# Similarities over 128 rows instead of 96 or 99, and unread products among the row sums

## The chip, the cores and the metric

The kernel runs on all 8 NeuronCores of one Trainium2 chip. Each core takes two of the sixteen images; the cores don't talk to each other. The metric is the device time in microseconds of the slowest core, as the median of the runs shown (lower is better).

## What is computed

The reference is a chain of three residual blocks over images of 56 x 56 places (3136 tokens) with 32 channels. The first is a shifted-window attention, the last a small mixture of experts. The change lies in the second, an attention of all tokens of an image with themselves, which is computed in 2 images for each core:

```python
xn  = x / max(norm(x), 1e-12)                  # x: 3136 tokens x 32 channels, normed
sim = einsum('bnd,bmd->bnm', xn, xn) / 0.5     # 3136 x 3136, symmetric
sim = softmax(sim, -1)
sim = sim + softmax(sim, -2)                   # a second softmax, over the first
y   = x - 0.1 * einsum('bnm,bmd->bnd', sim, x)
out = layernorm(y) * ln_weight + ln_bias
```

## The kernel before

Three stages follow each other on every core: `window_attention` (from 0 to about 103 us), `token_attention` (from about 106 to about 421 us) and `experts`. Each is a block of its own, with a barrier between them.

**Operands.** The 3136 tokens of an image are 25 tiles, 24 of 128 tokens and one of 64. Each token's unit vector is split into three half-precision parts, which are laid under each other: `left[i]` and `right[i]` (one of each for each image, allocated in `program`, L1735) hold 3 x 32 = 96 rows (`K_S`) by 3200 columns in 16 bits, so that one product over 96 rows is a similarity in nearly full precision. Three more rows (96 to 98, `K_P = K_S + 3` = 99 in all) carry the logarithm of each column's sum: in `left` they are the constant `XSCALE`, written by GpSimd in the window stage (L291), in `right` they are three parts of the logarithm, which SyncE's queue brings there later by DMA (`send_sums`, L1036).

**Jobs.** Everything that TensorE computes of similarities in `token_attention` is a list of jobs (`JOBS`, L847), written out by hand. Each job fills one of three (later two, then three) PSUM buffers in a ring, `ring_of(j)`. ScalarE takes the jobs in the same order and writes an exponential of each to SBUF.

- "s" jobs (L1064 to L1066) are for the row sums. As the matrix is symmetric only its upper part is computed: tile t covers columns 128 t to 3136, in 1 to 4 groups of at most 960 columns. That makes 54 jobs for an image (`S_GROUPS`), 26 of them in tiles 0 to 7 and 28 in tiles 8 to 24, with 40,000 columns in all, 18,496 of them in the last 28. A job is one or two products over `K_S` = 96 rows. ScalarE writes the exponential and the sum of its rows (`sums_group`, L1255); VectorE adds the part right of the diagonal to `e_sum` (`add_later`, L1004), from whose columns TensorE later forms column sums with products of one column (`column_sums`, L1083). There are 8 buffers between ScalarE and VectorE, so ScalarE can be at most 8 adds ahead.
- One "r" job for each image (L1074) turns the logarithms of the sums into rows.
- "p" jobs (L1067 to L1071) are for the probabilities: 100 for each image, 4 for each tile, of 784 columns each over `K_P` = 99 rows. ScalarE's exponential of a "p" job (`probabilities`, L1263) is the probability.

The order is: all "s" jobs of image 0, all of image 1 (with the "r" job of image 0 after the first 12), then the "p" jobs of both images. Column sums that are not done by then are put between the later jobs. After the four "p" jobs of a tile, VectorE squares and adds it into `wid` (`widen`, L1374, one instruction of 3136 columns for each of the 50 tiles), and TensorE multiplies it in 32-bit products with the tokens (`mix`, L1105: 8 products over 128 rows, each for 32 columns of the array) one tile later, and `wid` in 16-bit products (`mix_wide`, L1121) some tiles later. The first `widen` comes behind the last `add_later` in VectorE's order.

TensorE's order in the loop at L1172 to L1200 is job, then column sums or `mix`. A job waits only until ScalarE has emptied its buffer of the ring.

The few lines that the change touches:

```python
similar(in_banks(bank, rows_of(t), w), a, t, K_S, c0, w).then_inc(job_mm, 1)      # L1066, "s"
similar(bank[0:rows_of(t), :, 0:CH], i, t, K_P, b * GR, GR).then_inc(job_mm, 1)   # L1071, "p"
pool.memset(left[u][K_S:K_P, :], XSCALE).then_inc(scale_set, 1)                   # L291
```

The PSUM tensor `ps_y` (2 banks) is no part of the ring in the "s" jobs. Its second bank holds image 0's column sums; its first bank holds nothing until image 0's first `mix`.

Of the kernel before, what the change touches and what calls it, by code (L numbers as in the profile page):

```python
# [6 lines left out]
F16 = mybir.dt.float16  # L7
# [10 lines left out]
IMAGES = BATCH // CORES  # L18
# [22 lines left out]
XSCALE = 1024.0  # L41
# [92 lines left out]
def window_attention(nc, d, res):  # L134

    with ExitStack() as ctx:
# [3 lines left out]
        left, right = res["left"], res["right"]  # L140
# [85 lines left out]
        scale_set = sem("a_scale_set")  # L226
# [39 lines left out]
        def _(pool):  # L266
# [14 lines left out]
            for u in range(UNITS - 1):  # L281
                if u == UNITS - QUARTERS_ROW:
                    pool.wait_ge(ld_late, 16 * 6)
                    pool.tensor_tensor(centred[:], ident, const["block"], ALU.subtract).then_inc(centred_set, 1)
                pool.wait_ge(max_done, u + 1)
                s = prob[:, u % 2].rearrange("p w h k -> p (w h) k")
                pool.tensor_tensor(s, s, peak[:, u % 2, :, None].broadcast_to([P2, NWIN * 2, L]), ALU.subtract).then_inc(sub_done, 1)  # L287
                if u < IMAGES:

                    pool.wait_ge(sub_done, u + 1)  # L290
                    pool.memset(left[u][K_S:K_P, :], XSCALE).then_inc(scale_set, 1)  # L291
                    pool.wait_ge(scale_set, u + 1)

            r, columns = HROWS - SHIFT, ((0, HW - SHIFT, SHIFT), (HW - SHIFT, HW, 0))
# [342 lines left out]
        @block.vector  # L637
        def _(dve):

            dve.wait_ge(ld_x, 16)  # L640
            flat = x_cm[:].rearrange("p i j -> p (i j)")
            for g in range(XG):
# [99 lines left out]
            for u in range(UNITS + 2):  # L742
                n, b = divmod(u, QUARTERS_ROW)
# [9 lines left out]
            rows = ps_s[:, 1, 0:SHIFT * HW].rearrange("p (r c) -> p r c", c=HW)  # L753
# [38 lines left out]
            for i in range(IMAGES):  # L792
                for k, (t0, t1) in enumerate(PC):
                    dve.wait_ge(right_mm, len(PC) * i + k + 1)
                    n0, n1 = 128 * t0, min(128 * t1, N)
# [22 lines left out]
CH = N // 8  # L818
GR = 2 * CH
NGR = N // GR  # L820
K_S = 3 * C
K_P = K_S + 3
BANK = 512
NP = TILES * 128

# [14 lines left out]
COL_LAG, COL_SHARE = 10, 3  # L840
COL_END, COL_OUT = 5, 7
R_AT = 12
P_BUFS, W_BUFS, Z_SETS = 3, 8, 3

JOBS = [("s", 0, s) for s in range(NS)] + [("s", 1, s) for s in range(R_AT)] + [("r", 0, 0)] + [("s", 1, s) for s in range(R_AT, NS)]  # L847
for _q in range(TILES * NGR):
# [10 lines left out]
def ring_of(j):  # L859
    if j < SECOND:  # L860
        return j % 3
    return (j - SECOND) % 2 if j < LATE_RING else (0, 1, 3)[(j - LATE_RING) % 3]
# [23 lines left out]
def rows_of(t):  # L886
    return 128 if t < TILES - 1 else TAIL
# [28 lines left out]
def token_attention(nc, d, res):  # L916

    with ExitStack() as ctx:
# [3 lines left out]
        left, right, u_sc, centred = res["left"], res["right"], res["u"], res["centred"]  # L922
# [37 lines left out]
        ps_y = ctx.enter_context(nc.psum_tensor("b_ps_y", [128, 2, BANK], F32))  # L960
# [12 lines left out]
        job_mm, job_out = sem("b_job_mm"), sem("b_job_out")  # L973
# [17 lines left out]
        def in_banks(bank, m, w):  # L991

            return bank[0:m, 0:1, 0:w] if w <= BANK else bank[0:m, :, 0:w // 2]
# [37 lines left out]
        @block.sync  # L1031
        def _(sp):
            def send_sums(i):
                sp.wait_ge(job_out, job_done("r", i, 0))
                for a in range(3):
                    sp.dma_start(right[i][K_S + a:K_S + a + 1, :], r_row[a * TILES:(a + 1) * TILES, :]).then_inc(r_st, 16)  # L1036

            for i in range(IMAGES):
                send_sums(i)

        @block.tensor
        def _(pe):
            def similar(out, i, t, rows, n0, w):

                m = rows_of(t)
                for a in range(out.shape[1]):
                    h = w // out.shape[1]
                    end = pe.matmul(out[:, a, :], left[i][0:rows, t * 128:t * 128 + m],  # L1048
                                    right[i][0:rows, n0 + a * h:n0 + (a + 1) * h], start=True, stop=True)
                return end  # L1050

            def free_ring(j):

                if before_in_ring(j) is not None:
                    pe.wait_ge(job_out, before_in_ring(j) + 1)
                if j == LATE_RING + 2:
                    pe.wait_ge(y_ev, MIXED)

            def run(j):

                kind, a, b = JOBS[j]
                bank = ring[ring_of(j)]
                free_ring(j)
                if kind == "s":  # L1064
                    t, _, c0, w = S_GROUPS[b]
                    similar(in_banks(bank, rows_of(t), w), a, t, K_S, c0, w).then_inc(job_mm, 1)  # L1066
                elif kind == "p":  # L1067
                    i, t = divmod(a, TILES)
                    if t == 0 and b == 0:
                        pe.wait_ge(r_st, 48 * (i + 1))  # L1070
                    similar(bank[0:rows_of(t), :, 0:CH], i, t, K_P, b * GR, GR).then_inc(job_mm, 1)  # L1071
                else:
                    pe.wait_ge(rp, a + 1)
                    pe.transpose(bank[:, 0].bitcast(F16)[0:3 * TILES, 0:128], r_parts[:].rearrange("p a t -> p (a t)"), ident16[:]).then_inc(job_mm, 1)  # L1074
# [166 lines left out]
        def _(act):  # L1241
# [77 lines left out]
            for j, (kind, a, b) in enumerate(JOBS):  # L1319
                if (kind, a, b) == ("s", 1, R_AT - 4):  # L1320
                    column_sums(0)
                if (kind, a, b) == ("s", 1, R_AT - 2):
                    log_sums(0)
# [35 lines left out]
        def _(dve):  # L1359
# [52 lines left out]
            for k, s in enumerate(ADDS):  # L1412
                add_later(dve, 1, s)
                if s == R_AT - 5:
                    add_sums(dve, 0)
                if s == R_AT - 3:
                    split_sums(dve, 0)
# [299 lines left out]
def program(nc, d):  # L1717
    with ExitStack() as ctx:
        sb = lambda name, shape, dt=F32: ctx.enter_context(nc.sbuf_tensor(name, shape, dt))
        res = {"u": sb("u", [128, IMAGES, TILES, C]), "centred": sb("centred", [128, 128]),  # L1720
               "ident16": sb("ident16", [128, 128], F16)}

        for name in ("t4", "t2", "u2", "u2_t"):
            res[name] = sb(name, [128, IMAGES, COLS4])
        res["gate"] = sb("gate", [128, COLS4])
        res["best"] = sb("best", [128, 2, TOP])
        res["pack"] = sb("pack", [128, sum(PACK.values())])
        res["ident"] = unpacked(res["pack"])["ident"]

        res["late"] = sb("late_sb", [128, 2 * C + E + 1])  # L1730
        res["w1"], res["w1_b"] = sb("w1_sb", [128, E // LANES, H]), sb("w1_b_sb", [E, H])
        res["w2"], res["w2_b"] = sb("w2_sb", [H, E, C]), sb("w2_b_sb", [1, E, C])
        with ExitStack() as pairs:
            for side in ("left", "right"):
                res[side] = [pairs.enter_context(nc.sbuf_tensor(f"{side}{i}", [K_P, NP], F16)) for i in range(IMAGES)]  # L1735
            window_attention(nc, d, res)
            token_attention(nc, d, res)
        experts(nc, d, res)
# [40 lines left out]
```

## Time and profile before

| | |
|---|---|
| median of 3 runs | 445.86 us (444.98 to 447.35) |
| device time of the profiled execution | 447.19 us |
| span of its slowest core (core 3) | 445.4 us |
| spans of the eight cores | 436.6 to 445.4 us |
| TensorE busy on core 3 | 399.1 us, 90% of the span |
| VectorE, ScalarE, GpSimd busy | 368.5, 319.0, 82.9 us |
| mean granted clock of TensorE | 0.852 to 0.877 of full speed |

A granted clock of 1.00 is 2.4 GHz, one of 0.50 is 1.2 GHz. The span runs from a core's first to its last instruction. In the rows below PE is TensorE's products, PEld its weight loads, DVE is VectorE, ACT ScalarE, POOL GpSimd. What stands in brackets at a row's end is how long its engine had been idle and what it was waiting for. A product's row of the form `96*128 96x384 f16` is one over 96 rows of the array and 128 of its columns, through which 384 columns of data pass. One 32-bit product makes two rows of the trace.

### The profile page before, as it was taken

Reading aid. Unit: us, or ns where it says so; the run is one execution under the profiler, and the core shown is the slowest. Engines: PE = TensorE matmul, PEld = TensorE weight load, DVE = VectorE, ACT = ScalarE, POOL = GpSimd, SP = SyncE. Lnnn points to the kernel's source line nnn. Section 1 sums busy time; section 2 is a strip of 40 time slices with the busy share of each in tenths; the row PEclk is TensorE's granted clock in tenths of the full one; section 3 lists DMA queues with packets and bytes.
Section 4 is the critical chain, followed back from the end, with each engine's and each line's share of the span. In section 5 each row is a group of like instructions: output and inputs, shape, how many; then the busy total and the mean of one; then the engine's idle time right before and its main releaser. Section 6 shows DMA issues by size and latency. Waiting matters only on the chain. (4 is left out here: it accounts for less than half of the span.)

```text
span 445.4 us, 8940 instructions; the slowest of 8 cores (436.6 to 445.4 us)
## 1 busy us (share of the span) xinstructions
PE 399.1 (90%) x3639; PEld 198.5 (45%) x3639; DVE 368.5 (83%) x451; ACT 319.0 (72%) x572; POOL 82.9 (19%) x90
## 2 busy tenths in 40 slices
PE   6979999886999879999999999989899999999883
PEld 2757667673244634444333333333333333445360
DVE  2978999582999889996599999988799999984743
ACT  1476765576999779985588888767887777766631
POOL 1284433274300000000000312300000330312000
PEclk9899999997555555555699999999999999999986
DMA  6000000011000000000000000000000000000003
GB/s 189 1 2 3 4 3 1 1 45 32 0 1 0 1 1 3 0 2 0 1 0 1 1 2 1 0 3 2 1 1 0 1 1 1 2 0 2 0 3 74
DMA packets 3071, 4.34 MB, mean 10 GB/s; under 512 B 1123, under 2 KB 2005, under 8 KB 3030
## 3 DMA queue, kind: packets, MB, share of 16 engines
q1 hardware_dynamic: 2342, 2.81, 2.3%
q10 hardware_dynamic: 688, 0.96, 1.0%
q8 instruction: 29, 0.48, 0.4%
q14 instruction: 12, 0.10, 0.1%
HBM read 2.11 MB, written 0.82 MB: 7 GB/s over the span
## 5 line engine op out<-in xcount | busy, mean ns | idle before, releaser
L1374 DVE SCALAR_TENSOR_TENSOR b_wid<-b_prob 128x3136 f16<-128x3136 f32 (+1 forms) x50 | 173.8, 3500 | 17.4 <-ACT b_prob L1263 16.9
L1263 ACT ACTIVATE b_prob<-b_ps_p 128x784 f32<-128x784 f32 x138 | 108.6, 828 | 33.0 <-PE b_ps_p L1048 33.0
L1048 PE MATMUL b_ps_p<-right,left 99*128 99x392 f16 (+7 forms) x413 | 119.3, 403 | 12.6 <-ACT b_prob L1263 7.0
L1004 DVE TENSOR_TENSOR b_e_sum<-b_wid,b_e_sum 128x704 f32<-128x704 f32 (+11 forms) x98 | 82.5, 882 | 11.5 <-ACT b_wid L1255 6.9
L1048 PEld LDWEIGHTS b_ps_p<-right,left 99*128 99x128 f16 (+2 forms) x413 | 37.7, 115 | 71.9 <-ACT b_prob L1263 29.5
L1255 ACT ACTIVATE b_wid<-b_ps_p 128x704 f32<-128x704 f32 (+9 forms) x65 | 53.3, 866 | 1.9 <-PE b_ps_p L1048 1.2
L1048 PE MATMUL b_ps_r<-right,left 99*128 99x392 f16 (+9 forms) x137 | 48.0, 442 | 2.2 <-ACT b_prob L1263 1.8
L1105 PE MATMUL b_ps_y<-b_prob,u 128*32 128x512 f32 (+5 forms) x400 | 43.8, 535 | 0.0
L1105 PE MATMUL b_ps_r<-b_prob,u 128*32 128x512 f32 (+5 forms) x400 | 40.7, 499 | 0.0
L1263 ACT ACTIVATE b_prob<-b_ps_r 128x784 f32<-128x784 f32 (+1 forms) x34 | 28.1, 828 | 9.9 <-PE b_ps_r L1048 9.9
L1255 ACT ACTIVATE b_wid<-b_ps_r 128x768 f32<-128x768 f32 (+8 forms) x33 | 29.1, 882 | 0.5 <-PE b_ps_r L1048 0.4
L287 POOL TENSOR_TENSOR a_prob<-a_prob,a_peak 98x784 f32<-98x784 f32 x15 | 22.5, 1502 | 29.0 <-DVE a_peak L709 28.9
L1263 ACT ACTIVATE b_prob<-b_ps_y 128x784 f32<-128x784 f32 (+1 forms) x28 | 23.2, 828 | 5.5 <-PE b_ps_y L1048 5.5
L1479 POOL TENSOR_TENSOR b_z_sum<-u,b_over 128x160 f32<-128x160 f32 x2 | 1.1, 560 | 139.5 <-DVE b_over L1385 139.5
L1479 POOL TENSOR_TENSOR b_z_new<-u,b_over 128x160 f32<-128x160 f32 (+1 forms) x8 | 4.0, 506 | 117.6 <-DVE b_over L1385 117.6
L1483 POOL TENSOR_TENSOR b_z_sum<-b_z_sum,b_z_new 128x160 f32<-128x160 f32 (+1 forms) x8 | 25.5, 3186 | 0.6
L586 ACT COPY a_prob_t<-a_ps_t 98x784 f32<-98x784 f32 x16 | 13.0, 814 | 17.3 <-PE a_ps_t L401 17.3
L1048 PEld LDWEIGHTS b_ps_r<-right,left 96*128 96x128 f16 (+3 forms) x137 | 12.1, 113 | 28.7 <-ACT b_wid L1255 14.6
L1105 PEld LDWEIGHTS b_ps_y<-b_prob,u 128*32 128x32 f32 (+1 forms) x400 | 10.8, 114 | 25.7 <-issue 24.4
L1105 PEld LDWEIGHTS b_ps_r<-b_prob,u 128*32 128x32 f32 (+1 forms) x400 | 10.1, 108 | 22.3 <-issue 22.3
L590 ACT ACTIVATE a_prob<-a_prob 98x784 f32<-98x784 f32 x16 | 13.7, 859 | 8.5 <-POOL a_prob L287 8.3
L706 DVE TENSOR_TENSOR a_prob<-a_ps_s,a_bias 98x784 f32<-98x784 f32 x16 | 15.5, 970 | 4.8 <-PE a_ps_s L377 4.7
(300 smaller groups left out, 586.5 us busy)
## 6 DMA issues: line engine op xcount, KB each, us to landing
a_x_cm<-x SPq DMA_DIRECT2D x1, 784.0 KB, 7.3
w_sb<-w SPq DMA_DIRECT2D x2, 256.0 KB
t<-a_x_tile SPq DMA_DIRECT2D x8, 64.0 KB, 2.0
pack<-c_pack ACTq DMA_DIRECT2D x1, 408.0 KB, 8.7
t<-a_x_tile SPq DMA_DIRECT2D x8, 32.0 KB, 1.9
out<-d_o_all SPq DMA_DIRECT2D x1, 256.0 KB, 3.2
out<-d_o_all ACTq DMA_DIRECT2D x1, 256.0 KB, 4.3
pack<-c_pack SPq DMA_DIRECT2D x1, 161.0 KB
```

The lines of the kernel that those rows point to most:

```text
L287: pool.tensor_tensor(s, s, peak[:, u % 2, :, None].broadcast_to([P2, NWIN * 2, L]), ALU.subtract).then_inc(sub_done, 1)
L586: act.copy(prob_t[:, x % 2].rearrange("p (a w) t -> p a (w t)", a=2), ps_t[0:P2, :, 0:4 * P2]).then_inc(t_done, 1)
L590: act.activation(e, e, ACT.Exp).then_inc(exp_done, 1)
L706: dve.tensor_tensor(prob[:, u % 2].rearrange("p (a w) h k -> p a w (h k)", a=HALVES), ps_s[0:P2, :, 0:2 * QWIN * P2].rearrange("p a (w t) ...
L1004: eng.tensor_tensor(total, new, total, ALU.add).then_inc(added, 1)
L1048: end = pe.matmul(out[:, a, :], left[i][0:rows, t * 128:t * 128 + m], right[i][0:rows, n0 + a * h:n0 + (a + 1) * h], start=True, stop=True)
L1105: end = pe.matmul(y_banks[i][q * C:(q + 1) * C, k, 0:w], u_sc[0:m, i, t, :], prob[n % P_BUFS][0:m, n0:n0 + w], start=t == 0, stop=False)
L1255: act.activation(out.rearrange("p (a n) -> p a n", a=src.shape[1]), src, ACT.Exp, scale=2 / XSCALE ** 2, accum_out=sums[0:m, i, t, k:k + 1 ...
L1263: act.activation(prob[n % P_BUFS][0:m, c * GR:(c + 1) * GR].rearrange("p (a n) -> p a n", a=2), ring[ring_of(JOB["p", n, c])][0:m, :, 0:CH ...
L1374: dve.scalar_tensor_tensor(wid[n % W_BUFS][0:m], p, PSCALE * C1 / C2, p, ALU.add, ALU.mult, accum_out=w_sum[0:m, n:n + 1]).then_inc(w_done, 1)
L1479: pool.tensor_tensor(out, u_sc[:, i, t0:t0 + k], over[:, tiles[0]:tiles[0] + k, None].broadcast_to([128, k, C]), ALU.mult).then_inc(zs_eac ...
L1483: pool.tensor_tensor(z_sum[:, i, 0:k], z_sum[:, i, 0:k], out, ALU.add).then_inc(zs_done, 1)
```

## The change

`left` and `right` get 128 rows instead of 99. Rows 96 to 127 of `left` are all `XSCALE`. Rows 96 to 127 of `right` are set to zero by VectorE ahead of everything else that it does (ahead of L640), and rows 96 to 98 get the logarithms by DMA later, as before. Every similarity of "s" and "p" jobs is a product over all 128 rows; those that are new add zeros. Behind each "s" job of tiles 8 to 24 (28 jobs for each image) stands one more product of 256 columns over 128 rows, written to the first bank of `ps_y`, which nobody reads. It waits for nothing and raises no semaphore.

```diff
@@ window_attention, GpSimd
-                    pool.memset(left[u][K_S:K_P, :], XSCALE).then_inc(scale_set, 1)
+                    pool.memset(left[u][K_S:128, :], XSCALE).then_inc(scale_set, 1)
@@ window_attention, VectorE
         def _(dve):
 
+            for i in range(IMAGES):
+                dve.memset(right[i][K_S:128, :], 0.0)
             dve.wait_ge(ld_x, 16)
@@ constants
-K_P = K_S + 3
+UNREAD_FROM = 8
@@ token_attention, TensorE
-            def similar(out, i, t, rows, n0, w):
+            def similar(out, i, t, n0, w):
...
-                    end = pe.matmul(out[:, a, :], left[i][0:rows, t * 128:t * 128 + m],
-                                    right[i][0:rows, n0 + a * h:n0 + (a + 1) * h], start=True, stop=True)
+                    end = pe.matmul(out[:, a, :], left[i][:, t * 128:t * 128 + m],
+                                    right[i][:, n0 + a * h:n0 + (a + 1) * h], start=True, stop=True)
...
-                    similar(in_banks(bank, rows_of(t), w), a, t, K_S, c0, w).then_inc(job_mm, 1)
+                    similar(in_banks(bank, rows_of(t), w), a, t, c0, w).then_inc(job_mm, 1)
+                    if t >= UNREAD_FROM:
+                        pe.matmul(ps_y[:, 0, 0:256], left[a][:, 0:128], right[a][:, 0:256], start=True, stop=True)
...
-                    similar(bank[0:rows_of(t), :, 0:CH], i, t, K_P, b * GR, GR).then_inc(job_mm, 1)
+                    similar(bank[0:rows_of(t), :, 0:CH], i, t, b * GR, GR).then_inc(job_mm, 1)
@@ program
-                res[side] = [pairs.enter_context(nc.sbuf_tensor(f"{side}{i}", [K_P, NP], F16)) for i in range(IMAGES)]
+                res[side] = [pairs.enter_context(nc.sbuf_tensor(f"{side}{i}", [128, NP], F16)) for i in range(IMAGES)]
```

## Rows read from the trace of the kernel before

**Rows 1.** The page: busy engines, then TensorE and its granted clock in 40 slices

```profile
PE 399.1 (90%) x3639; PEld 198.5 (45%) x3639; DVE 368.5 (83%) x451; ACT 319.0 (72%) x572; POOL 82.9 (19%) x90
...
PE   6979999886999879999999999989899999999883
...
PEclk9899999997555555555699999999999999999986
```

**Rows 2.** Spans and mean granted clock, cores 3, 5 and 6

```profile
core 3: 445.4 us, clock 0.857
...
core 5: 445.0 us, clock 0.852
core 6: 436.6 us, clock 0.877
```

**Rows 3.** Stretches of core 3: us, busy PE, PEld, DVE, ACT, POOL, then PEclk

```profile
20.00:95.00 75.00, 67.73 (x1186) 51.44 (x1185) 64.15 (x103) 45.98 (x74) 34.93 (x29) 1.00 0.02 5
...
110.00:140.00 30.00, 29.83 (x92) 10.47 (x92) 27.39 (x30) 30.00 (x74) 4.71 (x2) 0.50 0.00 0
...
170.00:195.00 25.00, 24.98 (x85) 10.72 (x83) 23.85 (x30) 24.58 (x64) 0.00 (x0) 0.50 0.00 1
...
205.00:210.00 5.00, 5.00 (x28) 2.49 (x21) 1.97 (x3) 1.26 (x3) 0.00 (x0) 0.50 0.00 0
...
220.00:225.00 5.00, 4.50 (x35) 1.50 (x36) 4.07 (x3) 4.51 (x7) 0.00 (x0) 1.00 0.00 0
```

**Rows 4.** Timeline of core 3 around the start of the sums

```profile
106.55 1.51 PE L1048 MATMUL b_ps_p<-right,left 96*128 96x416 f16 x4 [3.68 <-POOL b_col_sum L1452]
...
114.75 1.03 ACT L1255 ACTIVATE b_wid<-b_ps_p 128x960 f32<-128x960 f32 x1
...
115.69 1.04 ACT L1255 ACTIVATE b_wid<-b_ps_p 128x960 f32<-128x960 f32 x1
```

**Rows 5.** Groups of core 3 from 106 to 160 us

```profile
L1004 DVE TENSOR_TENSOR b_e_sum<-b_wid,b_e_sum 128x768 f32<-128x768 f32 (+11 forms) x53 | 44.9, 891 | 9.2 <-ACT b_wid L1255 6.9
```

**Rows 6.** Waits of VectorE from 106 to 203 us: us in total, times, longest

```profile
DVE b_e_sum L1004 <- ACT b_wid L1255: 6.9, 3, 5.0
```

**Rows 7.** VectorE of core 3 from 202 us, in order of time

```profile
202.28 3.43 DVE L1374 SCALAR_TENSOR_TENSOR b_wid<-b_prob 128x3136 f16<-128x3136 f32 x1
...
208.75 3.42 DVE L1374 SCALAR_TENSOR_TENSOR b_wid<-b_prob 128x3136 f16<-128x3136 f32 x1 [3.03 <-ACT b_prob L1263]
...
216.33 3.43 DVE L1374 SCALAR_TENSOR_TENSOR b_wid<-b_prob 128x3136 f16<-128x3136 f32 x1 [4.14 <-ACT b_prob L1263]
...
220.93 3.42 DVE L1374 SCALAR_TENSOR_TENSOR b_wid<-b_prob 128x3136 f16<-128x3136 f32 x1 [1.17 <-ACT b_prob L1263]
```

**Rows 8.** VectorE of core 5 in the same stretch

```profile
210.83 3.42 DVE L1374 SCALAR_TENSOR_TENSOR b_wid<-b_prob 128x3136 f16<-128x3136 f32 x1 [3.03 <-ACT b_prob L1263]
...
217.15 3.43 DVE L1374 SCALAR_TENSOR_TENSOR b_wid<-b_prob 128x3136 f16<-128x3136 f32 x1 [2.89 <-ACT b_prob L1263]
```

**Rows 9.** VectorE of core 6 in the same stretch

```profile
207.26 3.43 DVE L1374 SCALAR_TENSOR_TENSOR b_wid<-b_prob 128x3136 f16<-128x3136 f32 x1 [2.74 <-ACT b_prob L1263]
...
211.34 3.43 DVE L1374 SCALAR_TENSOR_TENSOR b_wid<-b_prob 128x3136 f16<-128x3136 f32 x1 [0.64 <-ACT b_prob L1263]
...
214.73 3.42 DVE L1374 SCALAR_TENSOR_TENSOR b_wid<-b_prob 128x3136 f16<-128x3136 f32 x1
```

**Rows 10.** Timeline of core 3: the products of one tile's mix, second and fourth tile

```profile
210.84 3.00 PE L1105 MATMUL b_ps_y<-b_prob,u 128*32 128x512 f32 x16
...
221.39 1.60 PE L1105 MATMUL b_ps_y<-b_prob,u 128*32 128x512 f32 x16
```

**Rows 11.** One core 6 stretch: us, busy PE, PEld, DVE, ACT, POOL, then PEclk

```profile
205.00:210.00 5.00, 5.00 (x43) 2.34 (x36) 2.74 (x1) 3.08 (x4) 0.00 (x0) 0.91 0.00 0
```

**Rows 12.** Memsets of left (L291) on core 3; durations in ns

```profile
L291 POOL MEMSET left<- x2: 2759/2759/2759, 22.6 to 27.1; 3x3200 f16 x2
```

**Rows 13.** VectorE's first instruction on core 0

```profile
6.67 1.97 DVE L643 BATCH_NORM_STATS2 a_stats<-a_x_cm 128x6 f32<-128x392 f32 x4 [6.67 <-DMA a_x_cm<-x]
```

## The prediction

> **What bounds the kernel now.** I read the page first. TensorE is the busiest engine, but its granted clock is not the same throughout: it is 2.4 GHz in most slices and 1.2 GHz in a block of about ten, from slice 11 to slice 19 [rows 1]. The second view is the list of cores: they differ by 9 us although they run the same program, and the mean clock goes with the span, 0.877 on the fastest, 0.857 and 0.852 on the two slowest [rows 2]. The third is the table of stretches. From 20 to 95 us TensorE is busy 67.7 of 75 us and has its full clock. From 110 to 195 us it is busy all the time (29.83 of 30, 24.98 of 25) and has half of it [rows 3]. So being busy does not bring the clock back here. It was lost at the barrier between the stages, where TensorE stood for 3.7 us [rows 4], and what follows are products over 96 of the array's 128 rows in 16 bits. It comes back only after the sums are over and the 32-bit products of the mix run, over 128 rows and in all four groups of 32 columns: on core 6 right after 205 us (0.91 from 205 to 210), on core 3 between 215 and 220 [rows 11, 3]. The only thing in which the long stretch at half clock differs from the products that bring the clock back is how much of the array works, and the type; in rows, 96 against 128.
>
> What does the half clock cost? In the sums, less than one would think. ScalarE takes a group of 960 columns every 0.94 us (114.75 to 115.69), for which TensorE at half clock needs 960 x 0.91 ns = 0.87 us (four products of 416 columns take 1.51 us, so 0.91 ns for a column) [rows 4]; ScalarE is busy 30.00 of 30 us [rows 3], and VectorE's adds take 44.9 of the first 54 us [rows 5]. Of VectorE's waits in the whole of the sums, 6.9 us, one of 5.0 is the start; 1.9 us are left [rows 6]. The sums are bound by ScalarE and VectorE, TensorE close behind them.
>
> After the sums it is different. A tile's mix takes 3.00 us at half clock and 1.60 at full [rows 10], and with four jobs for each tile TensorE is the bound at half clock: from 205 to 210 us it is busy 5.00 and ScalarE 1.26 [rows 3]. VectorE, which needs 3.43 us for a tile, waits 3.03, 4.14 and 1.17 us ahead of tiles 1 to 3 on core 3, 3.03 and 2.89 on core 5, 2.74 and 0.64 on core 6 [rows 7 to 9]. Once the clock is up the waits are gone (on core 6 the tile at 214.73 follows at once on the one at 211.34). This is where the cores come apart: a core whose clock rises later is later by these waits until the end.
>
> **The change, part by part.**
>
> *128 rows in the similarities.* The number of columns that pass is the same, so at either clock a product lasts as long as before: 0. Weight loads have 128 columns as before: 0. What can change is the clock. The products that brought it back covered all 128 rows; that the new rows carry zeros I take as no hindrance, as the window stage holds the full clock with constants and masks that are largely zeros. I take it that the clock rises within the first groups of image 0, may fall once at the wait ahead of the "r" job, rises again in image 1's tiles, and is full when the first probabilities are computed.
>
> The gain in the probabilities, for the core that is then last: on core 3 the waits 3.03 + 4.14 + 1.17 = 8.3 us go, on core 5 3.03 + 2.89 = 5.9 us [rows 7, 8]. What is late next is VectorE itself, at 3.43 us for a tile, with ScalarE just under it. From the third tile on both cores are as before.
>
> The gain in the sums: bounded above by what VectorE waits for, 1.9 us [rows 6], plus some small gaps; below by 0, as ScalarE could be the one that is late. TensorE's column sums and first groups of image 1, which held ScalarE up, get faster, so I take 2.0 us, near the upper end, as the small gaps go too.
>
> *The unread products.* 28 for each image, 56 in all. At 0.91 ns for a column [rows 4], 256 columns are 0.23 us at half clock and half of that, 0.12 us, at full. At full clock TensorE needs 0.43 us for 960 columns of the 0.94 that ScalarE takes, and the unread product lies behind the job that ScalarE waits for: it is hidden by ScalarE, cost 0. If that cover goes, that is at half clock, it costs up to 56 x 0.23 = 12.9 us. What it brings is that TensorE does not go quiet where groups become short. Both bounds, 0 and 12.9 us, belong to different cases and come back below. In the last groups of image 1 the product also stands ahead of the first probability job, once 0.12 us: nothing.
>
> *The fills.* GpSimd's fill of 3 rows by 3200 takes 2.76 us [rows 12]; with 32 rows it has the same number of columns for each row, so 0 more, and what waits behind it on GpSimd waits as before. VectorE's two new fills stand ahead of its wait for x. The only fill of this size that the trace has is GpSimd's, so 2 x 2.76 = 5.5 us as the nearest bound; VectorE's first instruction is at 6.67 us on core 0, until when it waits for the DMA of x [rows 13]. They are hidden, with about 1 us to spare; below, nothing. If VectorE were half as fast as GpSimd it would cost 4.4 us on the path; I take 0. No DMA is added or moved, on SyncE's queue or another.
>
> **Sum.** Slowest core of the profile before: core 3, 445.4 us. After: core 3 at 445.4 - 8.3 - 2.0 = 435.1, core 5 at 445.0 - 5.9 - 2.0 = 437.1 us. Core 5, which gets to its first probabilities latest, is the last one: the slowest core gains 445.4 - 437.1 = 8.3 us. The profiled execution took 447.19 us, 1.3 above the median of 445.86. So 447.19 - 8.3 = 438.9 for that execution, and 445.86 - 8.3 = 437.6 for the median. For the first two tiles, in which column sums of image 1 and ScalarE may still hold VectorE for a few tenths, I add 0.4: **438.0 us**.
>
> The Trainium skill, in "TensorE: Matmul & The Clock Gate", Part 1, says that the gate goes by how busy TensorE has been of late, and that sustained work releases it. The stretch from 110 to 195 us speaks against it as it stands: busy throughout, and 1.2 GHz throughout [rows 3]. By that rule taken as it stands, 128 rows would change nothing of the clock, and the sum would be that of the first rival.
>
> **The rivals.**
>
> *The clock stays low in the sums (rows of zeros, or rows at all, don't count) and the unread products are paid.* For it: TensorE busy throughout at half clock, so what decides is not known for certain, and the type of the products differs as well as the rows. Against it: the stretch with the full clock has zeros too. Place: behind each of the 56 jobs from tile 8 on, where TensorE at half clock has hardly anything left (24.98 of 25 us busy from 170 to 195 [rows 3]). Price: 12.9 us, less what TensorE has left beside ScalarE, 0.94 - 0.87 = 0.07 us for a job, 56 x 0.07 = 3.9: 12.9 - 3.9 = 9.0 us, so 445.86 + 9 = 455. It decides as soon as the clock is low for more than about half of the 56 jobs. This is also the time that the rule above would give.
>
> *The clock rises only with the probabilities.* 99 rows become 128 there too, and the products follow each other closely. Then the sums pay 9.0 us and the waits of the first tiles are saved, 8.3 us on core 3: 446.5, no change.
>
> *It rises in the sums but doesn't hold*: at the wait ahead of the "r" job, in tiles 0 to 7 of image 1, which have no unread product, and in the last, short groups. Then part of the 56 products are paid and the first one or two tiles of probabilities still run at half clock. Half the gain: 442.
>
> *The gain is hidden elsewhere*: VectorE or ScalarE is the bound by itself in the first tiles. That ends between 438 and 442, and I count it in the forecast's range.
>
> **How the numbers follow.** Forecast (clock up through most of the sums and at the first probabilities): 0.72, from 434 (all cores as core 3, and 1 us more in the sums) to 441. Doesn't hold: 0.12, 442. Rises only with the probabilities: 0.08, 446.5. Stays low, or VectorE's fills are late: 0.08, 455. The range is 434 to 444: it leaves out the last two cases and little of the first two. A measurement of this kernel can tell about 0.5%, 2.2 us, from no change. Faster by over that (below 443.6): all of the forecast and nearly all of the second, 0.82. Within it: 0.09. Slower: 0.09.
>
> **What would show it.** In the profile after: PEclk at 9 or 10 tenths in slices 11 to 19, at most one or two dips; rows of 128x... in the similarities, with half the duration of those before; ScalarE still busy nearly throughout the sums; the adds end some 2 us earlier, near 200 us on core 3; and the first four squares of VectorE (L1374) follow each other at 3.4 us with no wait over 1 us. The spans of the cores come closer together, within about 4 us instead of 9. The forecast is wrong if the clock is still 0.50 in the 120s to 140s, if VectorE still waits over 2 us ahead of tiles 1 to 3, or if the adds end at the same time or later.

## The result, and the profile after

The changed kernel takes 439.28 us in the median (438.45 to 440.44), beside 446.45 us for the kernel before on the same chips. The ratio is 0.9847, with a 95% interval of 0.9813 to 0.9880: faster by 1.5%. I had forecast 438.0 us, with 434 to 444 as the range. In some executions, whatever the kernel, one die shows a lower granted clock and a longer time; the ratios here and below leave these out, the medians do not.

The page of the slowest core: busy engines, then TensorE and its granted clock in 40 slices.

```profile
PE 374.7 (86%) x3695; PEld 188.3 (43%) x3695; DVE 371.1 (85%) x453; ACT 318.9 (73%) x572; POOL 82.9 (19%) x90
...
PE   6979999886688777889999999989899999999883
...
PEclk9899999998969968999999999999899999999998
```

Beside [rows 1] the block of fives in slices 11 to 19 is gone; what is left are three short dips, to 6 and 8 tenths. TensorE does more (56 products more) and is busy 24 us less. The list of cores, as in [rows 2]:

```profile
core 3: 437.0 us, clock 0.962
...
core 5: 434.8 us, clock 0.965
core 6: 433.1 us, clock 0.958
```

The eight cores now lie within 4 us, before within 9. The stretches of core 3 (us, busy PE, PEld, DVE, ACT, POOL, then PEclk), as in [rows 3]:

```profile
106.00:110.00 4.00, 3.16 (x10) 1.00 (x10) 0.51 (x3) 2.19 (x5) 3.11 (x19) 0.57 0.02 6
110.00:140.00 30.00, 23.59 (x107) 9.32 (x105) 27.09 (x30) 30.00 (x75) 4.90 (x3) 0.89 0.00 0
140.00:170.00 30.00, 22.41 (x107) 11.62 (x107) 26.18 (x40) 25.05 (x69) 0.00 (x0) 0.83 0.01 2
170.00:195.00 25.00, 20.14 (x111) 8.57 (x110) 23.85 (x29) 25.00 (x65) 0.00 (x0) 1.00 0.00 1
...
205.00:210.00 5.00, 4.75 (x39) 1.85 (x41) 5.00 (x5) 4.10 (x6) 0.00 (x0) 1.00 0.00 0
```

The clock is lost at the barrier as before, and is back within the first groups of the sums. From 170 to 195 us TensorE is busy 20.14 of 25 us, less than before, and has its full clock. VectorE is busy 23.85 us there in both kernels, to the hundredth. That is the first sign that the sums have gained nothing. The timeline of core 3, first ScalarE where the sums begin, then VectorE's squares, shows it (as in [rows 7]):

```profile
107.81 0.86 ACT L1259 ACTIVATE b_e_sum<-b_ps_p 128x832 f32<-128x832 f32 x1 [4.37 <-PE b_ps_p L1050]
```

```profile
202.55 3.43 DVE L1378 SCALAR_TENSOR_TENSOR b_wid<-b_prob 128x3136 f16<-128x3136 f32 x1
...
205.90 3.42 DVE L1378 SCALAR_TENSOR_TENSOR b_wid<-b_prob 128x3136 f16<-128x3136 f32 x1
...
209.25 3.42 DVE L1378 SCALAR_TENSOR_TENSOR b_wid<-b_prob 128x3136 f16<-128x3136 f32 x1
...
212.59 3.42 DVE L1378 SCALAR_TENSOR_TENSOR b_wid<-b_prob 128x3136 f16<-128x3136 f32 x1
...
308.88 3.42 DVE L1378 SCALAR_TENSOR_TENSOR b_wid<-b_prob 128x3136 f16<-128x3136 f32 x1 [0.70 <-ACT b_prob L1267]
...
315.78 3.43 DVE L1378 SCALAR_TENSOR_TENSOR b_wid<-b_prob 128x3136 f16<-128x3136 f32 x1 [3.47 <-ACT b_prob L1267]
```

The clock of core 3 ahead of that last wait (a stretch with the same columns as above):

```profile
310.00:315.00 5.00, 4.23 (x22) 1.20 (x23) 2.31 (x2) 3.02 (x7) 0.00 (x0) 0.66 0.00 0
```

I divide each core's span into five parts by such rows. For core 3: until the first exponential of the sums (107.52 us before, 107.81 after: +0.3); from there to the first square, "the sums" (94.76 and 94.74: 0.0); first to fourth square (18.65 and 10.04: -8.6); fourth to last square (178.25 and 179.56: +1.3); last square to the end (46.22 and 44.85: -1.4). Together -8.4 us, which is 445.4 less 437.0. The +1.3 comes from the last wait above: between the two images the clock falls for a moment in this execution (0.66 from 310 to 315 us, 1.00 there in the kernel before), and VectorE waits 3.47 us where it waited 1.83 before, 1.6 us more; the other squares give 0.3 back. The -1.4 is the last stage, which the change leaves as it was and whose length differs from core to core in every kernel. The two happen to cancel.

### The profile page after: what moved, and what is told of

Same layout as the page of the kernel before. It is cut to its first block and busy times, and to the rows that moved or that the text cites. A ratio compares the mean times of both kernels' runs of the same rounds, so it can differ in the third digit from the quotient of the medians.

```text
span 437.0 us, 9054 instructions; the slowest of 8 cores (433.1 to 437.0 us)
## 1 busy us (share of the span) xinstructions
PE 374.7 (86%) x3695; PEld 188.3 (43%) x3695; DVE 371.1 (85%) x453; ACT 318.9 (73%) x572; POOL 82.9 (19%) x90
## 5 line engine op out<-in xcount | busy, mean ns | idle before, releaser
L1050 PE MATMUL b_ps_p<-right,left 128*128 128x392 f16 (+7 forms) x413 | 102.8, 347 | 18.5 <-ACT b_prob L1267 7.6
L1050 PEld LDWEIGHTS b_ps_p<-right,left 128*128 128x128 f16 (+1 forms) x413 | 32.4, 104 | 73.1 <-ACT b_prob L1267 30.0
L1259 ACT ACTIVATE b_wid<-b_ps_p 128x704 f32<-128x704 f32 (+9 forms) x65 | 55.5, 932 | 2.0 <-PE b_ps_p L1050 1.4
L1050 PE MATMUL b_ps_r<-right,left 128*128 128x392 f16 (+9 forms) x137 | 37.1, 353 | 7.6 <-ACT b_wid L1259 4.8
L1109 PE MATMUL b_ps_r<-b_prob,u 128*32 128x512 f32 (+5 forms) x400 | 42.1, 513 | 0.0
L1109 PE MATMUL b_ps_y<-b_prob,u 128*32 128x512 f32 (+5 forms) x400 | 40.3, 499 | 0.0
L1259 ACT ACTIVATE b_wid<-b_ps_r 128x768 f32<-128x768 f32 (+8 forms) x33 | 31.1, 943 | 0.4 <-PE b_ps_r L1050 0.4
L1259 ACT ACTIVATION_READ_ACCUMULATOR b_wid<-b_ps_p 128x1 f32 x65 | 22.7, 351 | 0.0
L1050 PEld LDWEIGHTS b_ps_r<-right,left 128*128 128x128 f16 (+1 forms) x137 | 10.0, 101 | 29.1 <-ACT b_wid L1259 16.7
```

Of the source, the lines that this page charges most:

```text
L1050: end = pe.matmul(out[:, a, :], left[i][:, t * 128:t * 128 + m], right[i][:, n0 + a * h:n0 + (a + 1) * h], start=True, stop=True)
L1109: end = pe.matmul(y_banks[i][q * C:(q + 1) * C, k, 0:w], u_sc[0:m, i, t, :], prob[n % P_BUFS][0:m, n0:n0 + w], start=t == 0, stop=False)
L1259: act.activation(out.rearrange("p (a n) -> p a n", a=src.shape[1]), src, ACT.Exp, scale=2 / XSCALE ** 2, accum_out=sums[0:m, i, t, k:k + 1 ...
```

## The experiments

The table has, for each kernel with several rounds, the median and the ratio, with its interval, to the kernel before as it was measured anew beside each (446.1 to 446.6 us in the median). The last four columns are worked out from each core's rows as above, in us, lowest to highest of the eight cores.

| kernel | median | ratio (95%) | sums | 1st to 4th square | 4th to last | last to end |
|---|---|---|---|---|---|---|
| before | 446.45 | | 94.7 to 94.8 | 13.4 to 18.7 | 178.2 to 178.3 | 43.7 to 46.2 |
| changed | 439.28 | 0.985 (0.981 to 0.988) | 94.5 to 94.7 | 10.04 on all | 177.7 to 179.6 | 43.7 to 46.3 |
| 1, rows only | 441.93 | 0.989 (0.978 to 0.999) | 94.5 to 94.7 | 12.9 to 13.6, one 10.04 | 177.9 to 178.3 | 43.7 to 46.2 |
| 2, unread only | 450.34 | 1.010 (1.006 to 1.014) | 99.7 on all | 11.1 to 16.3 | 178.2 to 178.3 | 43.7 to 46.2 |
| 3, rows in "p" | 442.34 | 0.990 (0.981 to 0.999) | 94.7 on all | 11.2 to 13.6 | 178.2 to 178.3 | 43.7 to 46.3 |
| 4, rows in "s" | 441.4 | 0.986 (0.977 to 0.996) | 94.5 to 94.7 | 10.04 to 11.3, one 13.3 | 177.6 to 178.3 | 43.7 to 46.2 |
| 9, unread from 17 | 438.86 | 0.985 (0.981 to 0.990) | 94.5 to 94.8 | 10.04 to 10.8 | 177.6 to 178.3 | 43.7 to 46.1 |
| 10, fills early | 439.26 | 0.985 (0.982 to 0.988) | 94.5 to 94.7 | 10.04 on all | 177.8 to 178.2 | 43.7 to 46.2 |
| 11, as 10 on before | 447.35 | 1.002 (0.999 to 1.006) | 94.7 on all | 13.3 to 16.2 | 178.2 to 178.3 | 43.7 to 46.2 |
| 12, tail | 439.75 | 0.984 (0.980 to 0.987) | 94.5 to 94.7 | 10.04 on all | 177.7 to 178.0 | 43.7 to 46.2 |

My theory after the result: the rows bring the clock back; the sums are paced by VectorE's adds, so the clock is worth nothing there; the gain is VectorE's waits ahead of its second to fourth square. The rivals: the unread products do it; or the rows matter in one of the two places only.

**1. The rows without the unread products.**

```diff
-                    if t >= UNREAD_FROM:
-                        pe.matmul(ps_y[:, 0, 0:256], left[a][:, 0:128], right[a][:, 0:256], start=True, stop=True)
```

> The change without the unread products: 128 rows in all similarities, nothing behind the jobs of tiles 8 to 24. Theory (the rows bring the clock back, and the sums are paced by VectorE, so that only the clock at the first probabilities counts): the clock rises in tiles 0 to 7 as in the changed kernel, falls to 1.2 GHz in the short groups of tiles 8 to 24, and is up again by the second or third tile of probabilities, as their products have 128 rows too; first to fourth square of VectorE within 10 to 13 us, 439 to 441 us. Rival (the unread products are needed to hold the clock until the probabilities): half of the gain is lost, first to fourth square 14 us or more, 442 to 444 us.

The rows of its stretches on core 3 (same columns as above):

```profile
110.00:140.00 30.00, 22.72 (x92) 8.25 (x90) 26.95 (x30) 30.00 (x75) 6.63 (x5) 0.85 0.00 0
...
170.00:190.00 20.00, 15.28 (x69) 5.21 (x68) 19.16 (x23) 20.00 (x51) 0.00 (x0) 0.91 0.00 0
190.00:195.00 5.00, 4.74 (x19) 2.43 (x19) 4.69 (x7) 4.71 (x13) 0.00 (x0) 0.56 0.02 3
...
200.00:205.00 5.00, 5.00 (x20) 2.42 (x22) 4.49 (x6) 4.23 (x7) 0.00 (x0) 0.50 0.00 0
205.00:210.00 5.00, 5.00 (x38) 2.13 (x34) 2.32 (x3) 2.22 (x4) 0.00 (x0) 0.74 0.00 0
```

The rows alone bring the clock back in the sums (0.85, 0.91), on seven of the eight cores it is lost in the last short groups and comes back two tiles into the probabilities. The sums last what they always last. First to fourth square takes 12.9 to 13.6 us on those seven: a little beyond my 10 to 13, short of the rival's 14. So the unread products are worth about 3 us there, against the 10.04 us of the changed kernel. The median of 441.93 us lies just beyond my 439 to 441; its interval (0.978 to 0.999) does not tell it from the changed kernel.

**2. The unread products without the rows** (96 rows in "s" jobs and unread products, 99 in "p").

```diff
-                    similar(in_banks(bank, rows_of(t), w), a, t, c0, w).then_inc(job_mm, 1)
+                    similar(in_banks(bank, rows_of(t), w), a, t, c0, w, 96).then_inc(job_mm, 1)
...
-                        pe.matmul(ps_y[:, 0, 0:256], left[a][:, 0:128], right[a][:, 0:256], start=True, stop=True)
+                        pe.matmul(ps_y[:, 0, 0:256], left[a][0:96, 0:128], right[a][0:96, 0:256], start=True, stop=True)
...
-                    similar(bank[0:rows_of(t), :, 0:CH], i, t, b * GR, GR).then_inc(job_mm, 1)
+                    similar(bank[0:rows_of(t), :, 0:CH], i, t, b * GR, GR, 99).then_inc(job_mm, 1)
```

> The unread products without the rows: 96 rows in the sums and in the unread products, 99 in the probabilities. Theory (rows count): the clock of 96-row products behind each other is at most for a moment at 2.4 GHz, the unread products are paid at 1.2 GHz wherever it is low; at most 9 us slower than before, 446 to 455 us. Rival (columns that pass count, not rows): the clock rises from tile 8 on, where jobs and unread products fill TensorE, and the time is that of the changed kernel, 438 to 440 us.

```profile
110.00:140.00 30.00, 29.88 (x98) 12.20 (x98) 27.34 (x30) 29.45 (x71) 6.33 (x4) 0.50 0.00 0
140.00:170.00 30.00, 27.08 (x109) 16.30 (x108) 24.23 (x39) 24.64 (x67) 0.00 (x0) 0.50 0.01 2
170.00:195.00 25.00, 25.00 (x95) 13.61 (x94) 23.85 (x28) 23.89 (x59) 0.00 (x0) 0.50 0.00 1
```

TensorE is busy 25.00 of 25 us and stays at 1.2 GHz on core 3, as on every core. The changed kernel has the same products with 32 more rows, is busy 20.14 us of 25, and runs at 2.4. The sums cost 99.7 us, 5.0 more than ever otherwise. The rival, columns alone, is out.

**3. and 4. The rows in the probabilities alone, and in the sums alone** (3 without unread products, 4 with them; `similar` is given 96 rows in "s" jobs, or 99 in "p" jobs).

> 128 rows in the probabilities alone, 96 in the sums, no unread product. Theory (the sums are paced by VectorE, only the clock at the first probabilities counts): the sums run at 1.2 GHz and last as long as before, 94.7 us from ScalarE's first exponential to the first square; the clock rises in the first tile of probabilities, ahead of the first mix or with it; first to fourth square 10 to 13 us; 439 to 442 us. Rival (the clock must be up ahead of the first probability): first to fourth square as before, 14 to 18 us, 444 to 446 us.

> 128 rows in the sums with their unread products, 99 in the probabilities. Theory (a clock that is up when the probabilities begin is held by their products and the mixes, also with 99 rows): as the changed kernel, 438 to 440 us, at most 1 us more where the first tile's four jobs let it fall. Rival (the probabilities need 128 rows as well): the clock falls in the first tile, and first to fourth square is 13 us or more, 442 us or more.

VectorE of core 3 in experiment 3:

```profile
201.64 3.42 DVE L1376 SCALAR_TENSOR_TENSOR b_wid<-b_prob 128x3136 f16<-128x3136 f32 x1
...
207.47 3.42 DVE L1376 SCALAR_TENSOR_TENSOR b_wid<-b_prob 128x3136 f16<-128x3136 f32 x1 [2.40 <-ACT b_prob L1265]
...
211.54 3.43 DVE L1376 SCALAR_TENSOR_TENSOR b_wid<-b_prob 128x3136 f16<-128x3136 f32 x1 [0.64 <-ACT b_prob L1265]
...
214.94 3.42 DVE L1376 SCALAR_TENSOR_TENSOR b_wid<-b_prob 128x3136 f16<-128x3136 f32 x1
```

With the clock at 1.2 GHz through all the sums, 29 more rows in the probabilities alone give more than half of the gain: first to fourth square takes 12.4 us in the mean of the cores, 15.8 before and 10.04 in the changed kernel. On core 3 the two waits add up to 3.0 us, before to 8.3 [rows 7]. The cases of 16 and 18.7 us are gone on all cores of this execution. In experiment 4 the clock was up on most cores when the probabilities began and was held there with 99 rows. On two cores it was low around the first tile, and they needed 11.3 and 13.3 us. The median of 441.4 us is beyond my 438 to 440: I had counted on 1 us more at most. So the rows in either place bring a good part of it, and only both together with unread products gave 10.04 us on all cores. Rows in both places without unread products (experiment 1) did no better than rows in the probabilities alone: the rows in the sums gained time only where the clock was held until the probabilities began, as on the one core of experiment 1 with 10.04 us. In their times the two can't be told from each other or from the changed kernel, as their intervals overlap.

**5. and 6. Half of each add, in the kernel before and in the changed one.** Half the columns of every add are left out, so the column sums are too small, and the scale of the logarithm is changed.

```diff
-            new, total = e[k % RING][:, lo - c0:lo - c0 + w], e_sum[i][:, lo:lo + w]
+            h = w // 2
+            new, total = e[k % RING][:, lo - c0:lo - c0 + h], e_sum[i][:, lo:lo + h]
...
-                act.activation(r_log[:, :, 0], r_sum[:, :, 0], ACT.Ln, scale=1 / PSCALE).then_inc(ln_done, 1)
+                act.activation(r_log[:, :, 0], r_sum[:, :, 0], ACT.Ln, scale=64 / PSCALE).then_inc(ln_done, 1)
```

> The kernel before, with each add of VectorE in the sums over only half of its columns (the other half of the column sums is left out, and the scale of the logarithm is changed so that numbers stay finite). Theory (VectorE's adds pace the sums, whatever the clock): the sums, 94.7 us from the first exponential to the first square in every kernel with the clock high or low so far, get shorter, to about 89 to 92 us, where ScalarE and TensorE at half clock are the bound. Rival (ScalarE paces them by itself): 94 us or more.

> The changed kernel with the same halved adds. Theory (VectorE hides what the clock would give in the sums): the sums get shorter than in the kernel before with halved adds, by 1 us or more, to about 87 to 90 us. Rival (nothing of the sums depends on the clock): the same length as there, within 0.5 us.

An add and the first square of core 3 in experiment 5, then in 6:

```profile
193.60 0.46 DVE L1005 TENSOR_TENSOR b_e_sum<-b_wid,b_e_sum 128x288 f32<-128x288 f32 x1 [0.21 <-ACT b_wid L1256]
...
199.89 3.43 DVE L1375 SCALAR_TENSOR_TENSOR b_wid<-b_prob 128x3136 f16<-128x3136 f32 x1 [4.14 <-ACT b_prob L1264]
```

```profile
190.21 0.46 DVE L1007 TENSOR_TENSOR b_e_sum<-b_wid,b_e_sum 128x288 f32<-128x288 f32 x1 [0.21 <-ACT b_wid L1260]
...
195.95 3.43 DVE L1379 SCALAR_TENSOR_TENSOR b_wid<-b_prob 128x3136 f16<-128x3136 f32 x1 [3.60 <-ACT b_prob L1268]
```

Now VectorE waits ahead of 88 of its 98 adds. The sums take 91.9 to 92.0 us at half clock on all cores (199.89 less the start at 107.86 on core 3) and 88.1 to 90.4, mostly 88.5, at full clock (195.95 less 107.42). So the clock is worth about 3.5 us of the sums once VectorE is out of the way, and 0.0 us with VectorE in it. That is where that part of the gain went.

**7. Zeros on both sides.** Rows 99 to 127 of `left` are zero too.

```diff
-                    pool.memset(left[u][K_S:128, :], XSCALE).then_inc(scale_set, 1)
-                    pool.wait_ge(scale_set, u + 1)
+                    pool.memset(left[u][K_S:128, :], 0.0).then_inc(scale_set, 1)
+                    pool.wait_ge(scale_set, 2 * u + 1)
+                    pool.memset(left[u][K_S:K_S + 3, :], XSCALE).then_inc(scale_set, 1)
+                    pool.wait_ge(scale_set, 2 * u + 2)
```

> The changed kernel with rows 99 to 127 of the stationary operand zero as well, not only those of the moving one. Theory (rows count by being in the product, whatever they hold): clock and times as the changed kernel, first to fourth square 10 to 11.5 us. Rival (a row must hold something other than zero on one side): the clock is low through the sums, they last 5 us longer through the unread products, as with 96 rows.

The clock of core 3 in the sums, which start at 115.4 us here:

```profile
115.00:145.00 30.00, 23.08 (x103) 8.56 (x101) 24.59 (x27) 29.58 (x73) 7.07 (x17) 0.90 0.00 0
...
175.00:200.00 25.00, 21.08 (x106) 8.55 (x103) 23.96 (x28) 25.00 (x65) 0.00 (x0) 0.92 0.01 1
```

Rows that hold nothing but zeros on both sides count like the others; first to fourth square takes 10.04 us on all cores. The single execution took 446.49 us, as in it the sums begin at 114.2 to 115.9 us, 7.3 to 9.1 us later core by core; two fills more ahead of them are the only other difference. GpSimd of core 3:

```profile
21.80 1.50 POOL L287 TENSOR_TENSOR a_prob<-a_prob,a_peak 98x784 f32<-98x784 f32 x1 [3.19 <-DVE a_peak L713]
23.36 2.76 POOL L291 MEMSET left<- 32x3200 f16 x1
26.18 2.76 POOL L293 MEMSET left<- 3x3200 f16 x1
29.02 1.50 POOL L287 TENSOR_TENSOR a_prob<-a_prob,a_peak 98x784 f32<-98x784 f32 x1
```

A fill takes 2.76 us with 3 rows and with 32. Why two of them, 5.5 us, delay the stage by more than that stays open.

**8. 112 rows** everywhere, unread products included (`left[i][0:112, ...]`, `right[i][0:112, ...]`).

> The changed kernel with 112 rows in all similarities and unread products. Theory (the number of rows counts, each one, not the groups of 32 that are touched): between the kernels with 96 and 128 rows; the clock rises from tile 8 on, where jobs and unread products follow each other closely, and only here and there in tiles 0 to 7. Rival (a group of 32 rows counts as soon as one of its rows is in use): the clock's dips as in the changed kernel, few in tiles 0 to 7.

```profile
110.00:140.00 30.00, 27.48 (x109) 11.46 (x108) 27.90 (x31) 29.99 (x75) 4.14 (x2) 0.68 0.00 0
140.00:170.00 30.00, 24.05 (x105) 12.79 (x105) 26.29 (x40) 25.07 (x69) 0.00 (x0) 0.72 0.01 2
170.00:195.00 25.00, 22.13 (x113) 10.40 (x111) 23.85 (x29) 24.82 (x65) 0.00 (x0) 0.86 0.00 1
```

Between 96 rows (0.50 in all three stretches, [rows 3] for two of them) and 128 (0.89, 0.83, 1.00). 112 rows touch the same four groups of 32 as 128 do. So the groups that are touched do not decide it alone; more rows within the last group count for more. Steps finer than 16 rows were not tried in the sums. First to fourth square takes 10.04 to 12.1 us. The one execution took 442.47 us.

**9. Unread products from tile 17 on only** (`UNREAD_FROM = 17`, 16 products instead of 56).

> The changed kernel with the unread products from tile 17 on only (8 jobs for each image instead of 28). Theory (only the clock at the first probabilities counts, and the last groups are where it is lost without them): the clock dips more often in tiles 8 to 16, the sums last 94.5 to 94.8 us all the same, first to fourth square 10 to 11.5 us on most cores: 438 to 440 us, no different from the changed kernel. Rival (the unread products of tiles 8 to 16 are needed too): first to fourth square 12 to 14 us as without any, 441 to 443 us.

```profile
110.00:140.00 30.00, 22.25 (x92) 8.31 (x90) 27.08 (x30) 30.00 (x75) 6.53 (x5) 0.87 0.00 0
140.00:170.00 30.00, 22.91 (x102) 12.36 (x102) 26.27 (x40) 25.49 (x70) 0.00 (x0) 0.77 0.01 2
170.00:195.00 25.00, 20.11 (x90) 8.31 (x91) 23.85 (x29) 24.87 (x66) 0.00 (x0) 0.86 0.00 1
195.00:200.00 5.00, 4.06 (x22) 1.68 (x20) 4.58 (x7) 4.65 (x16) 0.00 (x0) 1.00 0.01 2
```

The clock is lower here and there until 195 us, and full when it counts. 438.86 us: no different from the changed kernel. So 40 of the 56 unread products do nothing for the time that these runs can tell.

**10. and 11. GpSimd's fills moved to its start**, in the changed kernel and in the one before. After experiment 7 I took the existing fills for as dear as the added ones.

```diff
             pool.memset(ssq[:, FULL:], 0.0).then_inc(zeroed, 1)
+            pool.wait_ge(zeroed, 7)
+            for i in range(IMAGES):
+                pool.memset(left[i][K_S:128, :], XSCALE).then_inc(scale_set, 1)
+                pool.wait_ge(scale_set, i + 1)
...
-                if u < IMAGES:
-
-                    pool.wait_ge(sub_done, u + 1)
-                    pool.memset(left[u][K_S:128, :], XSCALE).then_inc(scale_set, 1)
-                    pool.wait_ge(scale_set, u + 1)
```

> The changed kernel with GpSimd's two fills of the left operands moved from behind its first two subtractions to its start, where it waits anyway until 16 us. One more such fill of 2.76 us for each image at the place where they stood made the window stage 7.7 us longer on every core. Theory (GpSimd is the bound of the window stage's first units, so each fill there is paid): the sums begin 4 to 8 us earlier than in the changed kernel, at 99 to 104 us, 431 to 436 us. Rival (the stage has some slack that the existing fills just use up): 0 to 2 us, 437 to 439 us.

> The kernel before with the same move of GpSimd's two fills (3 rows each). Theory: they last as long with 3 rows as with 32, so it gains as much as in the changed kernel, 4 to 8 us, 438 to 442 us, and the two gains add up. Rival (only fills of 32 rows are dear): no gain, 445 to 447 us.

My theory fell: 439.26 us for the one, a ratio of 1.002 for the other. GpSimd of experiment 11, by its timeline:

```profile
2.12 5.58 POOL L276 MEMSET left<- 3x3200 f16 x2
...
23.21 1.50 POOL L291 TENSOR_TENSOR a_prob<-a_prob,a_peak 98x784 f32<-98x784 f32 x1 [0.79 <-DVE a_peak L708]
29.06 1.50 POOL L291 TENSOR_TENSOR a_prob<-a_prob,a_peak 98x784 f32<-98x784 f32 x1 [4.35 <-DVE a_peak L708]
```

Where the fills stood, GpSimd's subtractions now wait for VectorE, the third one for 4.35 us, and it comes about when it came before. So the two fills that were there fit into slack, and taking them away gains nothing.

**12. More rows in the last stage.** The table shows that the last part takes 43.7 to 46.3 us; most cores lie at about 43.7, 44.7 or 46.2, in nearly every kernel. Its products are few-rowed or short.

```diff
-        ones = sb("d_ones", [1, 128])
+        ones = sb("d_ones", [128, 128])
...
             pe.matmul(ps_norm, same_row, norm[:], start=True, stop=True).then_inc(norm_mm, 1)
+            unread(2, 224)
...
-        res["w2"], res["w2_b"] = sb("w2_sb", [H, E, C]), sb("w2_b_sb", [1, E, C])
+        res["w2"], res["w2_b"] = sb("w2_sb", [H, E, C]), sb("w2_b_sb", [128, E, C])
```

(`w2_b` is filled with zeros by GpSimd ahead of its load into row 0.)

> The changed kernel with the same means in its last stage: the product of the second bias (L1682), over one row before, goes over 128 rows of which 127 are zero, and two unread products of 224 columns stand behind the norm's product, where TensorE waits 1.0 us. Theory (from the last square to the end takes 43.6, 44.7 or 46.1 us as the clock falls before, in or after the experts' products, so more rows there let fewer cores lose it): more cores at 43.6 to 44.8 us, the slowest core 1 to 2 us earlier, 437 to 438.5 us. Rival (the clock falls where there is nothing to add to, and the unread products are paid at 1.2 GHz): 439 to 440 us.

The same stretch of core 0 in the changed kernel, then in experiment 12:

```profile
420.00:425.00 5.00, 5.00 (x14) 3.38 (x14) 0.69 (x1) 0.28 (x1) 0.00 (x0) 0.50 0.00 0
```

```profile
420.00:425.00 5.00, 4.67 (x22) 3.03 (x22) 1.82 (x6) 0.28 (x1) 0.00 (x0) 1.00 0.01 3
```

In the profiled execution six of eight cores take 43.7 to 43.8 us for the last part, beside one in the changed kernel. That shows little by itself: in experiment 1, whose last stage is the old one, it is six of eight too. The slowest core is still one with 46.2 us, one that also began its sums latest, at 109.5 us. In time, 439.75 us with a ratio of 0.984, it can't be told from the changed kernel; the 437 to 438.5 us that I expected did not come. I found no version that is measurably faster than that one.

## Why the prediction was right, and where it was not

*The clock rises in the first groups, may fall once at the wait ahead of the "r" job, and is full at the first probabilities*: right on all cores for the beginning and the end (1.00 from 200 to 210 us on all eight). In between it fell more often than I said: at the turn between the images, which I had not named, to a mean of 0.50 to 0.63 for 5 us on every core, and again from 165 to 170 us; on core 3 also once in the first tiles (0.51 from 120 to 125 us). The type of the products, which I had left as another explanation, is out, as they are 16-bit products still. That rows of zeros would be no hindrance was an assumption; experiment 7 shows it, even with zeros on both sides.

*The gain in the probabilities, 8.3 us on core 3 and 5.9 on core 5*: right. Measured were 8.6 on core 3 (18.65 to 10.04) and 6.1 on core 5 (16.17 to 10.05). VectorE is what comes next, as said: four squares at 3.35 us without a wait. The 0.4 us that I added for the first two tiles was not needed.

*The gain in the sums, 2.0 us*: this step failed. It is 0.0 on core 3 and at most 0.2 on any core, and the adds of core 3 end no earlier (the first square behind them starts at 202.55 us, before at 202.28), which the prediction names as a sign of being wrong. I took VectorE's 1.9 us of waits [rows 6] for time that a faster TensorE would give back. The waits are the same to the hundredth after the change:

```profile
DVE b_e_sum L1006 <- ACT b_wid L1259: 6.9, 3, 5.0
```

Three rows from the turn between the images (core 3, TensorE then VectorE) show why:

```profile
151.80 0.38 PE L1087 MATMUL b_ps_y<-b_ones,b_e_sum 128*128 128x1 f32 x2 [0.60 <-DVE b_e_sum L1006]
...
153.66 0.38 PE L1087 MATMUL b_ps_y<-b_ones,b_e_sum 128*128 128x1 f32 x2 [0.48 <-DVE b_e_sum L1006]
...
157.21 0.83 DVE L1006 TENSOR_TENSOR b_e_sum<-b_wid,b_e_sum 128x640 f32<-128x640 f32 x1 [1.48 <-ACT b_wid L1259]
```

TensorE's late column sums of image 0 wait for VectorE's adds, image 1's jobs are queued behind them on TensorE, ScalarE waits for those, and VectorE for ScalarE. The wait at the end of that ring of waits is of VectorE's own making. Experiments 5 and 6 fit this from the other side: with half of each add gone, the sums do get shorter, and then the clock does count.

*The unread products cost nothing at full clock*: right. One takes 0.27 us from start to modelled end, in the shadow of ScalarE:

```profile
178.29 0.27 PE L1070 MATMUL b_ps_y<-right,left 128*128 128x256 f16 x1
```

*At half clock they cost 9.0 us*: too high. Experiment 2 has 5.0 us (94.7 to 99.7). I had taken 0.07 us of slack for each job from groups of 960 columns; the run shows (12.9 - 5.0) / 56 = 0.14 us hidden for each. The 56 jobs are shorter, 660 columns in the mean, and in short jobs TensorE has more room: ScalarE starts one of 448 columns at 148.44 us and the next at 149.11 on core 3 before, 0.67 us later, and TensorE needs 0.41 us for 448 columns at 0.91 ns each. How the room is spread over the 56 jobs was not measured.

*More rows cost no time in a product*: right. The groups of core 3 from 230 to 300 us, at full clock, before and after, have the same mean of 332 ns:

```profile
L1048 PE MATMUL b_ps_p<-right,left 99*128 99x392 f16 x92 | 21.2, 332 | 2.8 <-ACT b_prob L1263 2.8
```

```profile
L1050 PE MATMUL b_ps_p<-right,left 128*128 128x392 f16 x94 | 21.7, 332 | 3.7 <-ACT b_prob L1267 2.5 <-DMA right<-b_r_row 1.1
```

*The fills*: GpSimd's 2.76 us with 32 rows as with 3 was right. VectorE's take 1.39 us each, half of what I bounded them by, and end before 4.3 us, long ahead of x.

*Core 5 is the last, at 437.1 us*: the number is that of the slowest core, 437.0, but it is core 3. Core 5 came out at 434.8. It began its sums at 109.65 us before and at 107.61 after, which the change does not explain (over all kernels here but experiment 7 that start lies between 105.4 and 110.6 us on one core or another), and its last part was 1.3 us shorter. Core 3, forecast at 435.1, had the 2.0 us of the sums missing, and +0.3, -0.3, +1.3 and -1.4 us from the other four parts, 437.0 in all. So the 8.3 us came within 0.1 of the profile's 8.4 with one term wrong by 2.0 and another core in its place: that closeness is luck. In the medians the gain is 7.2 us.

*The first rival* (rows don't count) is out by experiments 1, 2 and 8. The Trainium skill, in "TensorE: Matmul & The Clock Gate", Part 1, has the gate go by how busy TensorE has been of late; taken as busy time alone, these runs do not bear it out. TensorE at 25.00 of 25 us stayed at 1.2 GHz (experiment 2), at 20.14 of 25 with 128 rows it had 2.4. *The second* is out too, as the clock rose in the sums. Both of its terms were too high: the unread products cost 5.0 us at half clock, not 9.0 (experiment 2), and with the clock low in all the sums the rows in the probabilities gain 1.0%, some 4 us, not 8.3 (experiment 3). Together that is still about a draw. *The third*, that it doesn't hold, is what experiment 1 shows, at about the 442 us that I gave it, though there no unread product is left to be paid.

## What to carry to other kernels

A TensorE that is busy all the time at 1.2 GHz should be looked at for the rows of the array that its products use; filling them up with zeros cost no time in the product here. Then ask where the clock is worth something: here only behind 200 us, not in the 95 us of the sums, where VectorE sets the pace. A wait that an engine ends up with after a ring of waits through the others is no slack until one has seen who started it.

## What the runs showed of the hardware

- Rows of zeros count for the clock as rows of data do (experiment 7), and it is not the groups of 32 that they touch alone: mean clock of the three stretches 0.50, 0.68 to 0.86 and 0.83 to 1.00 with 96, 112 and 128 rows.
- The clock can fall for a moment between the two images in the changed kernel and didn't in the one before: on two of eight cores, at 1.6 us each. It was seen again on one core of experiment 7 and on two of experiment 8, and on none in the other kernels. Whether the change has a part in it stays open.
- A product of 392 columns takes 332 ns in the mean at full clock over 99 rows and over 128.
- GpSimd fills 3 rows and 32 rows of 3200 columns in the same 2.76 us; VectorE fills 32 rows in 1.39 us.
